# Attention stacks filled by DMAs instead of matmuls, and an order of its own for each engine

## The diff under test

The layout of a stack changes from part-major (row = part x 16 + dimension) to dimension-major (row = dimension x 4 + part), with the shift in the last of the four parts. The stacks are no longer made by matmuls and copies: rows of `pk` are moved into every fourth row of a stack by DMAs, 12 for the queries of a batch from SyncE's queue and 12 for the keys from ScalarE's queue; one more DMA of the queries' queue sets their shift rows to zero first. The ones row of the key stacks is written once. The two shift rows of a half go in one DMA. `turn_attn` and `dense` use the `work` banks instead of `misc`. Each engine gets its own list of steps, with lags after TensorE's slot; residual load and store move to other slots. The `spread` matrix is no longer built.

```diff
-SHIFT_ROW = 3 * HD
+PARTS = 4
+SHIFT_ROW = PARTS - 1
...
+VALUES_AT, SHIFT_AT, TURN_AT = 3, 4, 8
...
+FRONT_SLOTS = {("turn_x", 0): 1, ("turn_x", 1): 2, ("project", 0): 5, ("project", 1): 6, ("project", 2): 9,
+               ("project", 3): 10, ("project_v", 0): 24, ("project_v", 1): 36}
+BACK_SLOTS = {("turn_attn", 0): 12, ("turn_attn", 1): 15, ("dense", 0): 18, ("dense", 1): 20}
...
+MOVE_SLOTS = {9: ("q", 0), 10: ("q", 1), 12: ("q", 2), 13: ("q", 3), 14: ("k", 0), 15: ("k", 1), 19: ("k", 2), 21: ("k", 3)}
...
+LAGS = {"tensor": {"turn_x": 0, "project": 0, "project_v": 0, "turn_attn": 0, "dense": 0, "values": 0, "shift": 0,
+                   "turn_out": 0},
+        "scalar": {"turn_x": 1, "project": 1, "turn_attn": 1, "values": 2, "shift": 1},
+        "vector": {"turn_x": 2, "project": 2, "project_v": 1, "turn_attn": 2, "dense": 1, "turn_out": 1},
+        "sync": {"shift": 2},
+        "gpsimd": {}}
...
+            def move_queries(where, par, t):
...
+                if t == 0:
...
+                    sp.dma_start(q_stack[par][SHIFT_ROW::HALF, :, :].bitcast(F32),
+                                 q_stack[par][PARTS + SHIFT_ROW::HALF, :, :].bitcast(F32)).then_inc(stack_in[0], 16)
+                for r, part in enumerate((0, 0, 1)):
+                    sp.dma_start(q_stack[par][r::PARTS, t::4, :].bitcast(F32),
+                                 pk[part][2 * HD * t:2 * HD * (t + 1), 0:2, :].bitcast(F32)
+                                 ).then_inc(stack_in[t // 2], 16)
...
-                if what == "stack_k":
-                    act.wait_ge(stack_psum, m * (QS + KS) + (stack_number[step] + 1))
-                    nc.scalar.activation(k_stack[par][:, i, :], work[bank][:], ACT.Identity,
-                                         bias=k.stack_bias[:]).then_inc(work_read[bank], 1)
...
+            def move_keys(m, where, par, t):
...
+                if t == 0:
+                    for tile in range(2, NPK):
+                        bank, before = where["project", tile]
+                        act.wait_ge(work_read[bank], before + 1)
+                for r, part in enumerate((0, 1, 0)):
+                    act.dma_start(k_stack[par][r::PARTS, t::4, :].bitcast(F32),
+                                  pk[part][2 * HD * t:2 * HD * (t + 1), 2:2 + KT, :].bitcast(F32)
+                                  ).then_inc(stack_in[t // 2], 16)
...
-                if what in ("stack_q", "stack_k"):
-                    kind, tile = (0, i // 4) if what == "stack_q" else (2, 2 + i // 4)
-                    if i % 4 == 0:
-                        put_away(m, ("project", tile))
-                    bank = take(m, step)
-                    nc.tensor.matmul(bank[:], k.spread[:, kind, i % 4, :], pk[0][:, tile, :], start=True, stop=False)
-                    nc.tensor.matmul(bank[:], k.spread[:, kind + 1, i % 4, :], pk[1][:, tile, :], start=False,
-                                     stop=True).then_inc(stack_psum, 1)
...
-                last = use["stack_k", (g + 1) * k_group - 1]
-                for at in (last - 1, last):
-                    put_away(m, front_steps[at])
+                if g < 2:
+                    pe.wait_ge(stack_in[g], (m + 1) * ((MOVES + 1 - g) * 16))
```

More of the change, by code:

```diff
@@ L100, in _ @@
                 pool.wait_ge(made, 2 + half)
[L102 to L113, removed]
 class RowNorm:
@@ new lines, in attention_steps @@
+def attention_steps(who, has_prev, has_next, front):
+    lags = LAGS[who]
+    side = []
+    for g in range(NG):
+        base = g * GROUP_UNITS
+        if g > 0 or has_prev:
+            side.append((base + VALUES_AT, ("values", g - 1)))
+            side.append((base + TURN_AT, ("turn_out", g - 1)))
+        if g + 1 < NG or has_next:
+            side.append((base + SHIFT_AT, ("shift", g + 1)))
+    if has_next:
+        side += [(FRONT_SLOTS[step], step) for step in front]
+    if has_prev:
+        side += [(slot, step) for step, slot in BACK_SLOTS.items()]
+    side.sort(key=lambda entry: entry[0])
@@ L203, in attention_steps @@
     steps = []
-    for slot in range(NG * GROUP_UNITS):
+    for slot in range(SLOTS):
         g, u = divmod(slot, GROUP_UNITS)
-        steps.append(("probs", g, u))
+        if who != "vector":
+            steps.append(("probs", g, u))
         ahead, unit = divmod(slot + LEAD, GROUP_UNITS)
-        if ahead < NG or has_next:
+        if who in ("tensor", "vector") and (ahead < NG or has_next):
             steps.append(("rowmax", ahead, unit))
[L210 to L225, removed]
@@ new lines, in attention_steps @@
+        steps += [step for at, step in side if step[0] in lags and at + lags[step[0]] == slot]
+        if who == "vector" and has_prev:
+            steps += NORM_SLOTS.get(slot, [])
+        if who == "gpsimd" and has_prev:
+            steps += {9: [("bias",)], 25: [("aggregate",)]}.get(slot, [])
+        if who == "scalar" and has_next and slot in MOVE_SLOTS and MOVE_SLOTS[slot][0] == "k":
+            steps.append(("move", *MOVE_SLOTS[slot]))
+        if who == "sync":
+            if has_prev and slot == 2:
+                steps.append(("residual",))
+            if has_next and slot in MOVE_SLOTS and MOVE_SLOTS[slot][0] == "q":
+                steps.append(("move", *MOVE_SLOTS[slot]))
+            if has_prev and slot == 32:
+                steps.append(("store",))
@@ L226, in attention_steps @@
     return steps
 def first_steps(front):
-    k_group = sum(step[0] == "stack_k" for step in front) // NG
     steps, units = [], 0
-    for i, step in enumerate(front):
+    for step in front:
         steps.append(step)
[L235 to L241, removed]
+        if step[0] == "project_v":
+            for _ in range(4):
+                steps.append(("rowmax", *divmod(units, GROUP_UNITS)))
+                units += 1
@@ L264, in attention_phase, with uses, bank_base, work_uses @@
     VN = NKV
-    q_group, k_group = QS // NG, KS // NG
     front_steps = [("turn_x", c) for c in range(HC)] + [("project", u) for u in range(NPK)]
-    for g in range(NG):
-        front_steps += [("stack_q", g * q_group + i) for i in range(q_group)]
-        front_steps += [("stack_k", g * k_group + i) for i in range(k_group)]
     front_steps += [("project_v", i) for i in range(VP)]
[L272 to L280, removed]
+    back_steps = [("turn_attn", c) for c in range(HC)] + [("dense", i) for i in range(TT // 2)]
+    bank_of = {step: i % 2 for steps in (front_steps, back_steps) for i, step in enumerate(steps)}
+    MOVES = 2 * (PARTS - 1) * 2
+    ONES_MOVES = 2 * (KS * S) // (TT * kv_heads * 2 * HD)
+    def uses(bank, steps):
+        return sum(bank_of[step] == bank for step in steps)
+    def bank_base(n, bank):
+        front, back = uses(bank, front_steps), uses(bank, back_steps)
+        if isinstance(n, int) and n == 0:
+            return front
+        return n * (front + back) + (front - back)
+    def work_uses(n, has_prev, has_next):
+        before = {}
+        counts = [bank_base(n, 0), bank_base(n, 1)]
+        for step in attention_steps("tensor", has_prev, has_next, front_steps):
+            if step in bank_of:
+                bank = bank_of[step]
+                before[step] = (bank, counts[bank])
+                counts[bank] = counts[bank] + 1
+        return before
+    first_uses = {step: (bank_of[step], i // 2) for i, step in enumerate(front_steps)}
+    last_uses = {step: (bank_of[step], (B - 1) * (uses(bank_of[step], front_steps) + uses(bank_of[step], back_steps))
+                        + uses(bank_of[step], front_steps) + i // 2) for i, step in enumerate(back_steps)}
     ctx = ExitStack()
@@ L420, in _, with move_shift @@
                 sp.dma_start(b_o[:], b_out.partition_broadcast(P)).then_inc(b_loaded, 16)
[L422 to L427, removed]
+            def move_shift(n, g, par, stored=None):
+                rows = n * NG + (g + 1)
+                if not isinstance(rows, int):
+                    rows = sp.compute_val(rows)
+                if stored is not None:
+                    wait_apart(sp, norm.out_stored, stored, k.made)
+                wait_apart(sp, shift_row, rows, k.made)
+                for a in range(2):
+                    row = a * HALF + SHIFT_ROW
+                    sp.dma_start(q_stack[par][row:row + 1, 2 * g:2 * g + 2, :].bitcast(F32),
+                                 shift[2 * a:2 * a + 2, :].bitcast(F32)).then_inc(shift_in, 16)
@@ new lines, in ones_row @@
+            def ones_row(par):
+                sp.wait_ge(k_blank, par + 1)
+                row, width = v_ones[par][:].rearrange("p t h d -> p (t h d)"), TT * kv_heads * 2 * HD
+                flat = k_stack[par][:].rearrange("p t s -> p (t s)")
+                for at in range(0, KS * S, width):
+                    sp.dma_start(flat[SHIFT_ROW::HALF, at:at + width].bitcast(F32), row[0:2, :]).then_inc(k_ones, 16)
+            sp.wait_ge(ones_made, 1)
+            ones_row(0)
+            ones_row(1)
```

(52 more changed lines are left out.)

152 lines of the change are left out of this document (81 added, 71 removed).

## The computation

```python
qkv = hidden_states @ W_qkv + b_qkv          # 16 heads of 16
scores = einsum('bhqd,bhkd->bhqk', q, k) * HD ** -0.5 + causal
out = einsum('bhqk,bhkd->bhqd', softmax(scores), v)
return out.reshape(b, s, H) @ W_dense + b_dense

x = layernorm(x + attention_0(x))
x = layernorm(x + sparse_ffn(x))
x = layernorm(x + attention_1(x))            # 16 query heads, 4 key heads
x = layernorm(x + mixture_of_experts(x))
```

## Baseline

| what | before |
|---|---|
| time, median of 3 | 2085.56 us (2085.31 to 2091.12) |
| the profiled execution: time, span | 2087.44 us, 2085.7 us |
| busy TensorE, VectorE, ScalarE, GpSimd | 1897.6, 1235.5, 964.0, 507.8 us |
| DMA packets, MB | 84436, 99.25 |
| row maxima on VectorE, L636 | 460.2 us |
| exponentials on ScalarE, L551 | 365.3 us |
| matmuls with the high part against `spread`, L763 | 224, 110.6 us |

### One profiled run, no edit

The page is one execution under the profiler, slowest core; times in us unless marked ns, Lnnn a source line. Parts: engine busy times, 40 slices in busy tenths (PEclk is TensorE's granted clock), DMA queues, the critical chain, the costliest instruction groups (busy, mean ns, idle before and its releaser), DMA issues. The chain is left out here.

```text
span 2085.7 us, 36213 instructions
## 1 busy us (share of the span) xinstructions
PE 1897.6 (91%) x11762; PEld 1401.2 (67%) x11762; DVE 1235.5 (59%) x3708; ACT 964.0 (46%) x1667; POOL 507.8 (24%) x644
## 2 busy tenths in 40 slices
PE   7999898998499999499989989966999999999998
PEld 4555565564388888455555555535888888888887
DVE  5677676774389898556666756633644443443443
ACT  3766565664243433156656655532433333333332
POOL 0222222223023333201222211210233232332332
PEclk9999999997799999779999999877999999999999
DMA  1001011000201010100110000005321221131120
GB/s 46 22 12 32 23 32 33 32 22 22 101 11 61 30 51 30 53 11 22 33 33 14 29 23 32 22 21 178 112 82 52 92 83 52 66 108 52 61 102 11
DMA packets 84436, 99.25 MB, mean 48 GB/s; under 512 B 12688, under 2 KB 74400, under 8 KB 84256
## 3 DMA queue, kind: packets, MB, share of 16 engines
q1 hardware_dynamic: 84256, 96.91, 14.2%
HBM read 79.32 MB, written 17.04 MB: 46 GB/s over the span
## 5 line engine op out<-in xcount | busy, mean ns | idle before, releaser
L636 DVE CUSTOM_DVE_ANT_0 a_masked<-a_s,key_mask 128x512 bf16<-128x512 f32 (+3 forms) x1024 | 460.2, 486 | 175.0 <-PE a_s L794 171.6
L551 ACT ACTIVATE a_probs<-a_t 128x512 f32<-128x512 f32 x640 | 365.3, 593 | 137.7 <-PE a_t L806 132.6
L458 POOL TENSOR_SCALAR_AFFINE_SELECT a_probs<-a_probs 128x256 f32<-128x256 f32 (+1 forms) x384 | 175.2, 488 | 802.2 <-ACT a_probs L551 802.2
L794 PE MATMUL a_s<-a_k_stack,a_q_stack 64*128 64x512 f32 (+3 forms) x1024 | 322.9, 384 | 11.5 <-DVE a_row_max L636 9.6
L806 PE MATMUL a_t<-a_q_stack,a_k_stack 64*128 64x512 f32 (+3 forms) x1024 | 301.7, 375 | 33.4 <-issue 22.7
L1448 POOL TENSOR_TENSOR f_hT_lo<-f_hidden,f_hT_hi 128x512 fp32r<-128x512 f32 x144 | 186.2, 1293 | 466.3 <-ACT f_hT_hi L1490 466.3
L806 PEld LDWEIGHTS a_t<-a_q_stack,a_k_stack 64*128 64x128 f32 x1024 | 166.7, 193 | 166.0 <-issue 114.1
L1574 DVE TENSOR_TENSOR f_silu<-f_silu,f_comb_rows 128x512 f32<-128x512 f32 x128 | 94.1, 736 | 217.7 <-ACT f_silu L1487 214.9
L1490 ACT ACTIVATE f_hT_hi<-f_hidden 128x512 fp32r<-128x512 f32 x144 | 91.0, 632 | 259.1 <-DVE f_hidden L1581 254.1
L794 PEld LDWEIGHTS a_s<-a_k_stack,a_q_stack 64*128 64x128 f32 x1024 | 168.6, 194 | 45.0 <-DVE a_row_max L636 26.0
L822 PE MATMUL a_o<-a_probs,a_v_ones 128*32 128x512 f32 (+3 forms) x2048 | 175.9, 490 | 4.3 <-POOL a_probs L458 4.3
(11 more groups left out here) (189 smaller groups left out, 3877.1 us busy)
## 6 DMA issues: line engine op xcount, KB each, us to landing
f_comb_rows<-comb_rows SPq DMA_DIRECT2D x64, 512.0 KB, 5.3
stream<-a_normed SPq DMA_DIRECT2D x16, 512.0 KB, 2.8
f_x_in<-stream SPq DMA_DIRECT2D x16, 512.0 KB, 4.8
f_x_res<-stream SPq DMA_DIRECT2D x16, 512.0 KB, 4.0
a_x_in<-_attn_hidden_states_dram SPq DMA_DIRECT2D x8, 512.0 KB, 4.5
a_q_stack<-a_shift SPq DMA_DIRECT2D x256, 2.0 KB, 1.7
a_x_res<-_attn_hidden_states_dram SPq DMA_DIRECT2D x8, 512.0 KB, 4.0
stream<-f_normed SPq DMA_DIRECT2D x8, 512.0 KB, 2.9
```

The costliest lines, as they stand in the source:

```text
L458: return nc.gpsimd.affine_select(out=blocks, in_=blocks, compare_op=ALU.is_ge, fill=0.0, base=0, pattern=[[0, count], [1, P]], channel_mul ...
L551: nc.scalar.activation(probs[g % 2][:, pair, unit, :], t_bank[u % 2][:], ACT.Exp, scale=SCALE).then_inc(exp_done, 1)
L636: last = nc.vector.tensor_tensor_reduce(masked[u % 2][:, col:col + keys], s_bank[u % 2][:, col:col + keys], k.key_mask[:, S - keys:], 1.0, ...
L794: last = nc.tensor.matmul(s_bank[u % 2][:, col:col + keys], q[:, qt * P:(qt + 1) * P], key[:, 0:keys], start=i == 0, stop=True, skip_group ...
```

## A guess before measuring

The prediction took TensorE to bound both attention stages. From 2086 us it took 123 for the removed matmul pairs, added 18 for waits between TensorE and VectorE and took 5 for separate orders: about 1976 us, range 1925 to 2030.

## On the chip

The kernel now needs 3.2% more time.

The changed kernel takes 2153.9 us (median of 4, 2146.82 to 2158.05), the kernel before 2088.14 us in the same comparison: ratio 1.0323, 95% interval 1.0299 to 1.0347. It is 66 us slower, where 110 us less were forecast.

A forecast was written before the change was run, and what follows sets the result against it.

The forecast's parts named there:

- Both attention stages are bound by TensorE, so what leaves TensorE's order shortens the stage: Both attentions: TensorE busy about 92 of 100 us, so removing 224 matmul pairs at 0.55 us takes out 123 us.
- Waits between TensorE and VectorE give back 15 to 20 us: Both attentions: score banks handed over in pairs, VectorE rising from 68 to about 77 of 100; 18 us added back.
- Separate orders remove some waits, worth perhaps 5 us: Engines' step lists: copies moved a slot after the matmuls they wait for, which removes some waits; 5 us less.
- ScalarE has room for the twelve issues: ScalarE in each batch: loses 224 copies overall, gains twelve transfer issues per batch, for which it has room; no time term.
- Start-up comes out even: First batch: its stacks are traded for memsets and transfers, with no net change in time.
- Late stacks are the strongest way to a slower kernel: Batch moves: 24 in series at 1.7 us make TensorE wait 11 us per batch, about 2140 us; slower given 0.08.

## Looking back

### Why the prediction was wrong

The forecast was 1976 us (1925 to 2030); measured were 2153.9 us, where the kernel before takes 2088.1. Taken in order:

- **"Both attention stages are bound by TensorE, so what leaves TensorE's order shortens the stage": this step failed.** It was read from TensorE being busy 92 of 100 us, a mean over slots with different limits. With 168 of the 224 pairs of stack matmuls, and the copies behind them, left out of the kernel before and nothing else changed, it took 2091.7 us against 2085.3 us, where the step priced 92 us less. In slots in which the stacks stood, both engines were full: TensorE was busy 7.38 and VectorE 7.34 of 7.38 us. With the pairs taken out, VectorE's same 32 instructions last 7.33 us, and TensorE is busy for 5.22 of them, with waits of 0.2 to 0.8 us. TensorE's idle time rises from 3.3 to 7.2 us in a batch of the first attention, and the time at 1.2 GHz from 3.4 to 17.6 us. As an estimate half of that rise, 7 us, is lost, since 32 value matmuls that take 2.36 us at the full clock take about 4.4 at the lower one. It shows best in the two slots with value matmuls behind the slots of the stacks: 11.1 us together instead of 6.1. The 4 us of idle time and the 7 us eat the 8.8 us that 16 pairs took (16 x 0.55).
- **"Waits between TensorE and VectorE give back 15 to 20 us": much too small, and the clock has no term at all.** In the two attentions of the changed kernel TensorE was idle for 136 us where it had been for 60, and at 1.2 GHz for 327 us where it had been for 135. An estimate: -123 for the 224 pairs at 0.55 us, + 76 of idle time, + 96 for half of the 192 us more at the lower clock is + 49 us; the attentions became 51 us longer. The starts added 23 us, and the last stage was 4 us shorter.
- That the thin load brings the clock down was tested in the kernel with the key moves on SyncE's queue by putting 98 pairs back in the slots without other work: about 44 us more matmuls, and it took 2115.4 us as against 2116.9 us without; the time at 1.2 GHz in the attentions fell from 289 to 203 us, and the clock in the first attention rose from 0.88 to 0.94. The Trainium skill, "TensorE: Matmul & The Clock Gate", section "A second HAM failure mode: psum-queue depth-cycling", tells of another kernel that micro-idles between groups of matmuls make the clock go back and forth between two levels. The trace agrees: 1.0 and 0.5 are the only levels in it, and without the stack matmuls the lower one came in or right behind slots with short waits. Waits do not explain each fall, though: at 1723.8 us of the kernel before, in the last stage, the clock fell although TensorE had been busy for 20.00 of the 20.00 us in front.
- **"Separate orders remove some waits, worth perhaps 5 us": wrong in sign.** With every lag of ScalarE, VectorE and SyncE set to zero (and the key moves on SyncE) the kernel took 2058.7 us, with the lags 2116.9: 58 us, the largest cost of a single part of the change that a run showed. Three waits of TensorE go with the lags, each about 20 us over the two attentions: for the projections' banks, which VectorE hands back two units of row maxima later; for the shift rows, which SyncE sends two slots later; and for the next batch's input, whose load stands behind them. The wait for the shift rows is 4.6 us in the changed kernel and grew to 20.2 only when the key moves went to SyncE, so less than the 58 us may be due to the lags in the changed kernel itself.
- **"ScalarE has room for the twelve issues": wrong.** It had room on average (62 of 100 us busy) but the three issues in a slot stand, 0.62 us each, in front of an exponential whose bank TensorE wants. With the key moves on SyncE's queue the kernel took 2116.9 us instead of 2153.9: 37 us, of which 18 of the 42.6 between the traces fell in the two starts.
- **"Start-up comes out even": wrong** by 23 us in the changed kernel. The key moves of the first batch hold ScalarE from 25.4 to 37.1 us; the weights that TensorE needs next are split only then. With the moves on SyncE the first exponential comes at 51.7 us instead of 62.1 (47.9 before).
- **"Late stacks are the strongest way to a slower kernel": not what happened.** In the trace of the changed kernel no wait of TensorE ends with a moved stack; of a batch's 24 moves, begun from 139.8 us on, the last landed at 163.7. Leaving the moves out altogether from the third batch on made the batches no shorter than beginning them on SyncE. A slower kernel had been given 0.08, with a wrong mechanism.

So the main cause of the outcome has two halves. The expected gain did not come: in the old order the stack matmuls removed by themselves are worth 0 and not 92 us, since VectorE was as full as TensorE in their slots, and TensorE, waiting there, fell to the lower clock. And the change brought two costs, measured one after the other: 37 us by the key moves on ScalarE, and 58 us by the lags once the key moves were gone from it. The sum runs 2085 (before), + 6 for the pairs taken out = 2092; to 2059 for the kernel with the moves on SyncE and no lags, so 33 us of gain for all the rest, TensorE's new slots, the back steps in the work banks, the moves in place of the last pairs; + 58 + 37 = 2154. The kernel before itself read 2083.9 to 2088.1 us in the comparisons that these times come from, so a term is good to a few us. The order of these steps is the order of the runs; the lags were taken out only with the key moves on SyncE, so their cost in the changed kernel itself is inferred. What in the 33 us is the slots and what the banks was not tried. Nor was the wait for VectorE separated from the clock that follows it: the runs changed both at once.

### What to carry to other kernels

An engine that is busy 92% next to one at 68% is not therefore alone in setting the pace. Look slot by slot which engine would end each slot if the work in question were gone, and where TensorE would then have short waits, price its next matmuls at half the clock. Before moving work off an engine by DMA, leave that work out under the old order and time it: it shows what the removal alone brings there, here nothing. A new order can still bring something: without the lags and with the key moves on SyncE the kernel took 2058.7 us, 27 us less than the one before. An issue of a transfer costs its queue's engine time in order (0.62 us here), so it belongs on an engine for which nobody waits, and not in front of small transfers that somebody waits for; and a reader that frees a bank should not be moved behind other work to spare that reader a wait.

### What the runs showed of the hardware

- Adding work can be free: 98 pairs of 512-column matmuls, about 44 us, changed the time by -1.5 us (2115.4 and 2116.9), as TensorE stood at the lower clock for 203 us in the attentions instead of 289.
- The same 32 value matmuls took 2.36 us at a granted clock of 1.0 and 4.4 to 4.5 us near 0.5.
- Beginning a transfer of 128 KB takes the issuing engine 0.61 to 0.63 us, on ScalarE as on SyncE, and more when many are under way: two in a row took 2.59 and 2.88 us in the first batch. In that stretch of the changed kernel no engine computes and the DMA engines are 94% busy at 244 GB/s:

```profile
30.00:37.00 7.00, 0.00 (x0) 0.00 (x0) 0.00 (x0) 0.00 (x0) 0.00 (x0) 0.50 0.94 244
```

- In the batches the same moves are hidden: with them on SyncE, 62.5 and 62.0 us a batch, without them 61.8 and 62.2.
